# Layer 0 of a graph kernel: slots begin four half slots sooner, query and MLP phases two half slots later

## The diff under test

The eight half slots ahead of slot 0 become four, so four tiles more are projected inside the slots (half slots 0 to 20, not 0 to 16), and the 25 k dots are spread over four half slots. The queries begin at half slot 23, not 21, and the MLP at 80, not 78. The number of slots and all instructions' shapes stay.

```diff
@@ -1579,8 +1579,8 @@
     THIRD_BANK = 165
     WEIGH, SUM = 5, 6
     SLOTS0 = GROUPS + SUM
-    EARLY = 8
-    PROJECT, QUERY, MLP = -EARLY, 21, 78
+    EARLY = 4
+    PROJECT, QUERY, MLP = -EARLY, 23, 80
     with Phase(nc, "score_mix_sum") as ph:
         ps = S.ps
         got = S.got
```

## What the kernel has to compute

```python
xn = _layernorm(x, axis=-1)
x = x + _L0_gnn_ref(xn, ...) + _L0_mix_ref(xn[None], ...)[0]
# _L0_gnn_ref
h = x @ Wv + bv
q = h @ wq + bq
k = h @ wk + bk
e = q[src] + k[dst]
c = jnp.where(e > 0, e, NEG_SLOPE * e)
m = jax.ops.segment_max(c, dst, num_segments=n)
ex = jnp.exp(c - m[dst])
s = jax.ops.segment_sum(ex, dst, num_segments=n)
out = jax.ops.segment_sum(h[src] * (ex / s[dst])[:, None], dst, num_segments=n)
# _L0_mix_ref, 8 heads
qkv = jnp.einsum('nfc,oc->nfo', x, Wqkv)
q, k = jax.nn.elu(q) + 1.0, jax.nn.elu(k) + 1.0
kv = jnp.einsum('nshd,nshm->nhmd', k, v)
z = 1.0 / (jnp.einsum('nlhd,nhd->nlh', q, jnp.sum(k, axis=1)) + EPS_ATTN)
t = jnp.einsum('nlhd,nhmd,nlh->nlhm', q, kv, z)
x1 = layer_norm(t + x, ln1_g, ln1_b)
y = jnp.einsum('nfc,oc->nfo', gelu(x1 @ W1.T + b1), W2) + b2
return layer_norm(y + x1, ln2_g, ln2_b)
```

## Where the time went without the edit

| | |
|---|---|
| time, median of 3 | 2069.75 us (2067.72 to 2073.85) |
| profiled execution | 2071.92 us, span 2070.2 us |
| granted TensorE clock, mean | 0.932 |
| busy PE / DVE / ACT / POOL | 84% / 62% / 54% / 47% |
| layer 0's phase with the slots | begins at 53 us |

### One profiled run, no edit

How to read it: one execution, slowest core, us unless ns; L and a number is a source line. 1 busy time by engine, 2 the same in 40 slices (tenths; PEclk the granted TensorE clock), 3 DMA queues, 4 the chain that set the end, 5 groups by cost and what they waited for, 6 DMA issues and landing times. The chain is left out here.

```text
span 2070.2 us, 37638 instructions
## 1 busy us (share of the span) xinstructions
PE 1740.8 (84%) x9605; PEld 1434.1 (69%) x9606; DVE 1287.5 (62%) x4809; ACT 1113.4 (54%) x3142; POOL 966.7 (47%) x1083
## 2 busy tenths in 40 slices
PE   4788887778788279999999476899999999967898
PEld 3456665666555179999999365777777777757898
DVE  7568886667677811111111597899989999974311
ACT  3366667777675223333333132677777777755543
POOL 1747777776664311111111545776777777500000
PEclk8799998998899689999999798999999999988999
DMA  5635555444440655555554533454444455400000
GB/s 161 162 93 143 134 133 131 128 130 115 115 104 14 213 195 183 186 187 181 178 178 153 120 95 101 130 149 122 127 128 127 129 130 130 105 9 6 14 21 25
DMA packets 144266, 252.64 MB, mean 122 GB/s; under 512 B 36722, under 2 KB 98984, under 8 KB 143976
## 3 DMA queue, kind: packets, MB, share of 16 engines
q0 software_dynamic: 45408, 124.48, 23.4%
q1 hardware_dynamic: 89524, 118.58, 18.7%
q10 hardware_dynamic: 9172, 7.75, 1.1%
HBM read 229.87 MB, written 20.85 MB: 121 GB/s over the span
## 5 line engine op out<-in xcount | busy, mean ns | idle before, releaser
L2593 POOL DMA_INDIRECT _and_layer_el_of_sources<-el_table,src_by_step x420 | 400.4, 953 | 174.0 <-issue 94.9
L1721 POOL DMA_INDIRECT xn_of_sources<-h_table,src_by_step x415 | 399.7, 963 | 160.9 <-issue 93.6
L2251 PE MATMUL ps<-xn_of_sources,_mix_sum_weighted_onehot 128*128 128x257 f32 x840 | 279.5, 431 | 25.1 <-DVE edge_sums L1965 20.6
L3154 PE MATMUL ps<-_and_layer_el_of_sources,ance_and_weighted_onehot 128*128 128x257 f32 x840 | 259.1, 395 | 35.4 <-DVE xn_then_edge_sums L2951 31.2
L3120 PE MATMUL ps<-combine_and_layer_er,e_and_layer_dst_onehot_T 128*128 x840 | 259.3, 393 | 21.7 <-DMA _and_layer_el_of_sources<-el_table,src_by_step 17.6
L1067 ACT ACTIVATE experts_hidden_T<-ps,experts_g_b_b 128x128 f32<-128x128 f32 x448 | 127.6, 368 | 270.3 <-PE ps L1110 270.3
L1965 DVE TENSOR_TENSOR edge_sums<-edge_sums,ps 128x257 f32 x399 | 165.1, 414 | 105.9 <-PE ps L2251 78.2
L1110 PEld LDWEIGHTS ps<-experts_xe_T,experts_expert_w 128*128 128x128 f32 x1792 | 210.2, 193 | 6.3 <-DVE experts_xe_T L1033 2.3
L1110 PE MATMUL ps<-experts_xe_T,experts_expert_w 128*128 128x128 f32 x1792 | 210.8, 276 | 2.9 <-DVE experts_xe_T L1033 2.9
L1121 PE MATMUL ps<-expert_w,experts_hidden_T 128*128 x896 | 202.8, 379 | 0.8 <-DVE experts_y_rows L1041 0.8
L3154 PEld LDWEIGHTS ps<-_and_layer_el_of_sources,ance_and_weighted_onehot 128*128 128x128 f32 x840 | 153.9, 194 | 70.8 <-DVE xn_then_edge_sums L2951 42.2
(11 more groups left out here) (464 smaller groups left out, 3145.8 us busy)
## 6 DMA issues: line engine op xcount, KB each, us to landing
experts_expert_w<-in_eW SPq DMA_DIRECT2D x56, 1024.0 KB, 5.0
score_mix_sum_rel_bcast<-rel_by_step_rows SPq DMA_DIRECT2D x84, 160.0 KB, 3.2
bine_and_layer_rel_bcast<-rel_by_step_rows SPq DMA_DIRECT2D x105, 128.0 KB, 3.1
expert_w<-in_eW SPq DMA_DIRECT2D x8, 1024.0 KB, 10.6
y_by_slot<-experts_y_rows ACTq DMA_DIRECT2D x56, 128.0 KB, 1.7
xn_of_sources<-h_table,src_by_step POOLq DMA_INDIRECT x420, 3.0
_and_layer_el_of_sources<-el_table,src_by_step POOLq DMA_INDIRECT x420, 3.0
h_table<-xn_and_x SPq DMA_DIRECT2D x5, 642.5 KB, 4.1
```

The lines of the kernel that those rows point to most:

```text
L1721: nc.gpsimd.indirect_dma_start(got[:, g % LANES, j, :], None, S.htab_dram, bass.IndirectOffsetOnAxis(ap=S.srcX[:, g * GROUP + j:g * GROUP ...
L2251: mm(ps[:, sums_bank(m), 0:D + 1], hotw[:, g % 2, j, :], got[:, g % LANES, j, :], start=True, stop=True).then_inc(ph["sums_psum"], 1)
L2593: nc.gpsimd.indirect_dma_start(got[:, g % LANES, j, :], None, S.eltab_dram, bass.IndirectOffsetOnAxis(ap=S.srcX[:, g * FOUR + j:g * FOUR + ...
L3154: mm(ps[:, sums_bank(m), 0:D + 1], hotw[:, g % 2, j, :], got[:, g % LANES, j, :], start=True, stop=True).then_inc(ph["sums_psum"], 1)
```

## Timing with the edit

New time over old: 1.0022, so close to no change.

| | median | runs |
|---|---|---|
| before | 2071.6 us (2064.05 to 2077.15) | 20 |
| after | 2076.95 us (2071.59 to 2082.52) | 20 |

The ratio is 1.0022, with a 95% interval of 1.0012 to 1.0033: the change makes the kernel 0.22% slower, about 4.6 us. The time lies at the upper edge of the range that was forecast, and on the other side of before.

The account below looks back on a forecast made before the run. It took the slot sequence, TensorE's and VectorE's work in program order, as the limit. Terms of -8.0 (front), +6.2 (slots) and +1 us (waiting) gave -0.8 us from 2069.75 us: 2069.0 us, range 2060 to 2077.

Parts of the forecast that it names:

- What bounds the stage: Around the change the slot sequence limits: TensorE and VectorE work in program order in each slot; GpSimd's gathers are not late.
- The front: Ahead of slot 0, four projection half slots go; VectorE's k scalars start at about 68.8 instead of 76.81 us, 8.0 us sooner.
- The four tiles in slots 9 and 10: Added projections make these slots 7.4 us each on TensorE, where slot 9 took 4.6 us.
- The guess of 1 us: VectorE builds key-value blocks in half slot 22, TensorE's last sum for them comes in 23: about 1 us of waiting.
- Front and tiles about cancel: Whole sum: -8.0 us at the front, +6.2 us for slots, +1 us waiting, giving -0.8 us, in effect no change.
- The step that failed: Everything behind the added projections moves back one slot; no cost was entered for queries and MLP meeting the score chain differently.
- the slot that the end loses: In the last stretch, where sums stand almost alone, one slot fewer: 4.0 us saved.
- a rival alone: Query and MLP work meets the four-slot score chain differently: 0.5 us more in some twenty chunks, 2079 us; slower 0.19.

## Looking back

### Why the prediction was wrong

The main cause of the measured 0.22% is where the MLP phase comes to lie: at half slot 80 and not 78, its 25 items fall otherwise between the sums and the score chain that runs every four slots. With only the phases later (queries at 23, MLP at 80; below, the phases alone) and the front untouched, the kernel took 2076.94 us, ratio 1.0041 (1.0024 to 1.0058), the same median as with the whole change (2076.95 us). With the whole change but the MLP at 85 it took 2069.57 us, 0.9991 (0.9975 to 1.0007), which is clear of the whole change (1.0012 to 1.0033), and with the MLP at 86 2072.5 us, 1.0013 (0.9996 to 1.0029).

Point by point:

- What bounds the stage. Said: the slots' own work on TensorE and VectorE, not GpSimd's gathers. The runs bear it out as far as they go: the gathers waited 13.1 us for the first free lane before, and every gain and loss that was traced showed in the slots' own pace.
- The front. Forecast: the k scalars 8.0 us sooner. In the traces they came 10.0 us sooner, 66.82 and not 76.81 us. Of this, 1.4 us are a first key feature that came earlier (63.68 and not 65.04 us), which it also did with the phases alone (63.65 us). Against that kernel, TensorE's target keys ahead of slot 0 are 8.6 us sooner (69.51 and 78.14 us). Right, and a little more than forecast.
- The four tiles in slots 9 and 10. Forecast: 7.4 us for each slot. They take 7.14 and 6.93 us. Right. The guess of 1 us for VectorE's wait at the key-value blocks was 0.65 us; with the blocks built one half slot later the wait was gone and the kernel took 2078.05 us, no less than with it.
- Front and tiles about cancel. Forecast: 0.8 us left over. At the end of slot 11 the kernel after the change is at 155.67 us and the one with the phases alone at 155.84 us, which looks like a full match, but part of it is luck of the clock: slot 0 took 7.01 us after the change, with 3.4 us of it at half clock, and 5.33 us with the phases alone. The four tiles gave back 6.85 of the 8.63 us, over slots 9 to 12. So at the same clock some 1.8 us of gain would be left, by my estimate from these slots.
- The step that failed is the one that was left at zero. The sum moved the queries and the MLP back by one slot as a block and counted only the slot that the end loses. The change in how its items meet the four-slot chain stood as a rival alone, at 0.5 us in each of some twenty chunks (sets of four slots) and 2079 us. It was the outcome, at about half that sum: at an equal clock the place cost 5.1 us in 42 slots, or 0.5 us for each of ten chunks. The same 42 slots took 284.4 us before and 293.9 us after, 289.5 us with the phases alone, and 293.5 us with the whole change and the key-value blocks one half slot later.
- What the 9.5 us are made of. At the clock of before (65.4 and 65.0 us at half clock in these slots) the place costs 5.1 us: TensorE's waits for the Gelu, for a chunk's exponential and for the finished MLP row are 58.2 us with the phases alone, against 48.6 us before. The rest of the 9.5 us goes with a lower granted clock: in the trace after, TensorE had 86.7 us at 1.2 and not at 2.4 GHz in the MLP stretch, 22 us more than before. There the three waits are only 53.0 us; over the window of the MLP, which is 8 us longer than before, TensorE is busy 5.5 us longer and idle (the window less the busy time) 2.5 us longer. With the phases alone it is the other way about: 3.0 us less busy and 6.0 us more idle in a window 3 us longer. In part the low clock is the draw of this run; but all three kernels with the MLP at 80 have a lower mean clock over all their runs (0.929 to 0.931) than the five others (0.932 to 0.934), 0.930 over 44 runs against 0.933 over 106. Over 29 runs of the kernel before, made in one session, the time is 1.05 us longer for each 0.001 of mean clock that is lost, so 0.003 is about 3 us by my estimate. That the place causes the lower clock is argued from this pattern and wasn't shown by a run of its own.
- Not the number of table loads. After the change, ScalarE loads the Gelu table 13 times in this stage and not 10, as an Exp and a Sqrt no longer stand next to each other in two places and the last Gelu falls behind one more Exp. Three such loads forced into the kernel before left it at 2071.13 us, 1.0006 (0.9988 to 1.0023), and its 42 slots at 284.5 us. They didn't stand where the change has its own, each ahead of a Gelu that TensorE waits for, so a part of the longer Gelu wait may still be theirs. The Trainium skill, in "ScalarE: Activation LUTs", section "What ACT_TABLE_LOAD costs", gives about 2.66 us for each switch, of which 1283 ns are the load and the rest a drain. The trace of that kernel has the 1283 ns, but no drain beside it, and the measurement decides: a load starts at 445.07 us, 0.02 us behind the end of the activation before it, and the next activation starts 1.30 us later. At 2.66 us a switch the three loads alone would have been 8 us of ScalarE's time, an estimate from that page; the kernel's time can't tell this from the 3.9 us of the trace, as it stayed within its noise.

What stays open is which items make the bad pattern at 80. Slot for slot the kernels with the MLP at 80 nearly repeat one pattern, and those at 78 and 86 another, so it isn't chance. But the total of TensorE's waits doesn't rank the good places (54.9 us at 86, 59.0 at 85, 63.5 at 87), and no run moved single items. The MLP at 78 couldn't be kept with the slots begun sooner, as the queries had to move to half slot 23: 80 is the first half slot at which the layer norm behind the queries of half slot 23 is complete, so that variant wasn't tried.

### What to carry to other kernels

When a phase of a software pipeline is moved by a few places, its work isn't a block that keeps its price: here two half slots came with 5 to 9 us over 42 slots that do the same work, 5 of them at an equal clock, which is more than the sooner start left over. Price a shift by its new neighbours, and try the places around the forced one; here the medians with the MLP at 85 and 86 were 7 and 4 us under that at 80 with the rest of the change in place, though only the one at 85 was clear of the noise. And count what front-loading gives back: moving four tiles took 8.6 us off the front and put 6.85 us back into slots that had little idle time to hold them.

### What the runs showed of the hardware

Where the granted clock was the same, slots came out alike to some hundredths of a microsecond: those with sums and two projections took 7.15 and 7.39 us in the kernel after and 7.14 and 7.40 us with only the phases later. Slot 0 took 5.33 us there and 7.01 us in the kernel after, where 3.4 us of it were at half clock: 1.7 us more. The clock isn't so reproducible: from 70 to 200 us, the same program text up to slot 10 had 13.7 us at half clock in the kernel before and 6.8 us with only the phases later, and the latter reached slot 6 at 116.02 and not 121.55 us. A lead of 5 us in one pair of traces is no effect of a change unless the clock of the stretch is the same.

A switch of ScalarE's function table took 1.28 us, with no further time beside it, and three more of them in some 280 us didn't show in the kernel's time.
